# A zero tile on TensorE through the start, mask rows and a second rope by DVE, and decoder loads in two passes, in an attention and feed-forward kernel

## The chip, the cores and the metric

One Trainium2 chip, one core. The metric is the device time of one execution in microseconds (us), as the median of three runs. All tensors are float32 in HBM; scores are taken as bfloat16 parts.

## What is computed

For eight batches of 256 tokens with 128 channels:

```python
y   = clip((x * style[b]) @ W.T * dcoef[b] + bias, -256, 256)   # style, dcoef from cond
q,k = rope(y @ Wq.T + bq), rope(y @ Wk.T + bk); v = y @ Wv.T + bv   # 16 heads of 8
att = softmax(causal(q @ k.T / sqrt(8))) @ v
x   = x + att @ Wo.T + bo
U   = (cond @ W_dec + b_dec).reshape(8, 129, 30)                # decoder
out = x @ (U @ V)[:, :-1] + (U @ V)[:, -1]                      # weights and bias per batch
x   = x + gelu(out @ bin(w1).T + b1) @ bin(w2).T + b2           # signs times mean magnitude
```

## The kernel before

Five engines run programs of their own and meet through semaphores: TensorE (PE), VectorE (DVE), ScalarE (ACT), GpSimd (POOL) and SyncE (SP), which issues most DMAs. The order of each program is written out by hand.

**Front of a batch b.** ACT modulates x (`modulate`), PE multiplies (`y_product`), ACT scales (`demodulate`), DVE clips, PE makes q and k (`qk_product`), ACT takes them out of PSUM (`take_qk`). The rope is two half products with the sine, one with the cosine, and a sum (`rope_sine`, `cosine`, `rope_sum`). ACT makes the first bfloat16 part (`part1`); three more operations split the rest (`split`: REST, a copy, REST again). In the kernel before, DVE does the rope and the split of batch 0; for batch 1 DVE does the sines and the sum and POOL the cosine and the split; from batch 2 on POOL does all of it.

**Stacks.** SP stores the parts to HBM (`store_parts`, four DMAs) and reads them back, spread by head, into the tiles QS and KS (`stack_rows`, eight DMAs of 64 or 128 KB in two halves). There are three pairs of these tiles; batch b uses pair b % 3. Rows 48 and up of each pair hold mask rows, the same for all heads. DVE writes pairs 0 and 1 (`set_rows`, a copy over 128x4096 for QS and one for KS); pair 2 is copied from pair 0 by two DMAs on ACT's queue (`copy_rows`, line 653).

**Scores twice.** For each batch PE makes the scores once for the maxima (`scores_for_max`, 12 units, into the PSUM tiles PSM), which DVE reduces (`reduce_max`, line 989). The negated maxima are turned on PE (`turn_max`), copied by ACT (`take_max`) and put by DMA into two rows of QS (`place_max` on SP; `place_first_max` on ACT for the first half of batch 0). Then PE makes the transposed scores (`scores`, 12 units, into PST), ACT exponentiates (`exponent`), PE multiplies with v (`pv`, lines 440 and 443).

**Steps and ticks.** After the start there are seven steps s = 0 to 6 with twelve ticks each. In step s PE makes the scores of batch s and the scores for the maxima of batch s + 1, the front of batch s + 3 (y at tick 2, q and k at tick 4, v at tick 6) and the tail of batch s - 1 (pv at tick 0, turns, out product). `part1(s + 3)` stands on ACT at tick 11, ahead of `exponent(s, 11)`. SP's program per step is: `place_max(s, 1)`, `stack_rows(s + 2)`, `place_max(s + 1, 0)`, `store_parts(s + 3)`. In step 4 `turn_decoded` follows these: a store of UDEC to HBM, a wait for it to land, and two loads that turn it into UT. Unit 6 of the scores of batch s waits for what `place_max(s, 1)` places.

**Loads.** SP loads the inputs at the start, the decoder's weights (968 KB) and the rest of x (768 KB) last. `load_ffn` on ACT issues MATS, VDEC, W12 and W12N, 1.3 MB in all, together at tick 0 of step 1.

**End.** After the steps come batch 7's scores, `decode_weights` (16 products over 30 rows and two small ones, line 484), o2, hidden and output products, in a list written by hand.

Of the kernel before, what the change touches and what calls it, by code (L numbers as in the profile page):

```python
# [31 lines left out]
P = 128  # L32
B = 8
# [3 lines left out]
H = 16  # L37
# [19 lines left out]
def build(nc, xT, condaff, wvecs, wqkvT, rope, rowsb, wdec, mats, vdec, w12, w12n, zeros2, outT):  # L57
    with ExitStack() as ctx:
# [30 lines left out]
        ROOT = sb("ROOT", [P, 2])  # L89
        UDEC = sb("UDEC", [2 * B, UC])  # L90
# [72 lines left out]
        third_set = sem("third_set")  # L163
# [82 lines left out]
        def _(sp):  # L246
# [8 lines left out]
            sp.dma_start(X[:, 2 * L:], xT[:, 2 * L:]).then_inc(in_x, 16)  # L255

# [53 lines left out]
            for s in range(-3, B + 1):  # L310
# [8 lines left out]
                if s == B - 4:  # L319
                    turn_decoded()  # L320
# [13 lines left out]
        def _(pe):  # L334
            mm = pe.matmul


            pe.wait_ge(in_first, 32)
            mm(PIN[:, 0:B], AFF[:, :], COND[:, :], start=True, stop=True).then_inc(prep_psum, 1)
            pe.wait_ge(prep, 3)  # L340
# [146 lines left out]

            y_product(0)
            qk_product(0)
            y_product(1)  # L490
            decode(0)
            v_product(0)
            qk_product(1)
            y_product(2)
            v_product(1)
            decode(1)
            qk_product(2)
            decode(2)
# [4 lines left out]
            scores_for_max(0, 3)  # L503
            scores_for_max(0, 4)
            scores_for_max(0, 5)
            scores_for_max(0, 6)
            scores_for_max(0, 7)
            scores_for_max(0, 8)
            scores_for_max(0, 9)
# [4 lines left out]
            for s in range(B - 1):  # L514
                front, tail = s + 3 < B, s > 0
                for tick in range(12):
# [4 lines left out]
                    if tick == 6 and tail:  # L521
                        turn_heads(s - 1)
# [11 lines left out]
                    if tick == 6 and front:  # L534
                        v_product(s + 3)
                    if tick == 9 and tail:
                        out_product(s - 1)
                    if tick == 10:
                        turn_max(s + 1, 0)
# [59 lines left out]
            scores(B - 1, 4)  # L599
            o2_product(0)  # L600
            scores(B - 1, 5)
            scores(B - 1, 6)
            turn_heads(B - 2)
            scores(B - 1, 7)
            scores(B - 1, 8)
            out_product(B - 2)
            o2_product(1)
            scores(B - 1, 9)
            scores(B - 1, 10)
            h_product(0, 0)  # L610
            scores(B - 1, 11)
# [5 lines left out]
            h_product(0, 1)  # L617
            h_product(0, 2)
            turn_out(B - 1)
            h_product(0, 3)  # L620
            f_product(0, 0)
# [3 lines left out]
            f_product(0, 1)  # L625
# [4 lines left out]
            f_product(0, 2)  # L630
            f_product(0, 3)
            o2_product(3)
            f_product(1, 0)
            h_product(2, 1)
            f_product(1, 1)
            f_product(1, 2)
            h_product(2, 2)
            h_product(2, 3)
            f_product(1, 3)
            h_product(3, 0)  # L640
            h_product(3, 1)
            h_product(3, 2)
            f_product(2, 0)
            h_product(3, 3)
            f_product(2, 1)
            f_product(2, 2)
            f_product(2, 3)
# [577 lines left out]
```

## Time and profile before

| | |
|---|---|
| median of three runs | 174.82 us (174.20 to 175.29) |
| profiled execution, its own time | 174.84 us |
| its span, first to last instruction | 173.0 us |
| mean granted TensorE clock over the span | 0.961 |
| busy: PE / DVE / ACT / POOL | 146.1 / 110.1 / 102.9 / 59.6 us |

All rows are of this one execution; its time is its span and 1.84 us around it. Engine names: PE is TensorE's matmuls, PEld its weight loads, SPq and ACTq are DMA issues. PEclk 1.00 is 2.4 GHz and 0.50 is 1.2 GHz. "idle before" is the time for which the engine stood just ahead of the instruction, and "<-" what ended that. L12 is line 12.

### The profile page before, as it was taken

How to read it: one execution, taken by the hardware profiler on the slowest of the kernel's cores; microseconds unless marked ns; L12 is line 12 of the kernel's file. 1: busy time of each engine (PE TensorE's matmuls, PEld its weight loads, DVE VectorE, ACT ScalarE, POOL GpSimd, SP SyncE). 2: the span in 40 equal slices, each digit the busy share in tenths (PEclk: the TensorE clock that was granted, in tenths of full speed). 3: DMA queues.
4: the chain of work that ended last, by engine and by line, in shares of the span. 5: the costliest groups of instructions: out<-in, count | busy, mean ns of one | idle time of the engine just before them, and what ended most of it. 6: DMA issues, size and time to landing. Idle time of an engine off the chain costs nothing.

```text
span 173.0 us, 4167 instructions
## 1 busy us (share of the span) xinstructions
PE 146.1 (84%) x1587; PEld 106.7 (62%) x1590; DVE 110.1 (64%) x216; ACT 102.9 (59%) x213; POOL 59.6 (34%) x60
## 2 busy tenths in 40 slices
PE   1579807859979879999989998399999999999992
PEld 1336306448859748958959957378879766454471
DVE  0376765965939876966957958374964582627352
ACT  3243540077939847958949939368946686644600
POOL 7000399242971970773872872400000000000000
PEclk9999996987999999999999999969998799999999
DMA  4999748633858383813632834370000000000303
GB/s 93 236 356 204 177 130 176 146 72 97 179 143 269 112 156 101 166 46 89 148 100 72 164 72 102 85 136 3 6 2 5 3 4 0 0 0 3 118 10 115
DMA packets 14802, 17.71 MB, mean 102 GB/s; under 512 B 2166, under 2 KB 12006, under 8 KB 14612
## 3 DMA queue, kind: packets, MB, share of 16 engines
q1 hardware_dynamic: 14086, 14.82, 34.6%
q10 hardware_dynamic: 696, 2.62, 5.9%
q8 instruction: 13, 0.21, 0.5%
q14 instruction: 7, 0.06, 0.1%
HBM read 10.64 MB, written 5.37 MB: 93 GB/s over the span
## 4 chain that ended last, share of the span: by engine, by line
PE 36%; POOL 22%; issue 12%; DMA 11%; DVE 5%; ACT 5%; SPq 5%; ACTq 1%; POOLq 0%; DVEq 0%
PE PSM L582 6%; POOL RS L887 6%; PE PST L564 4%; POOL REST L901 4%; POOL PARTS L907 4%; PE POUT L440 3%; DMA QS<-NM 3%; DVE MX L989 3%; POOL RC L880 3%; POOL RP L895 3%; PE PIN L551 3%; ACT PARTS L696 3%; DMA parts<-PARTS 2%; POOL PARTS L904 2%; PE PSM L387 2%
## 5 line engine op out<-in xcount | busy, mean ns | idle before, releaser
L989 DVE TENSOR_REDUCE MX<-PSM 128x2 f32<-128x512 f32 (+1 forms) x96 | 61.4, 684 | 25.5 <-PE PSM L387 24.9
L711 ACT ACTIVATE PX<-PST 128x512 f32<-128x512 f32 x96 | 52.1, 593 | 9.9 <-PE PST L418 8.2
L387 PE MATMUL PSM<-KS,QS 128*128 128x128 bf16 x256 | 35.8, 229 | 7.0 <-DMA KS<-parts 6.7
L387 PEld LDWEIGHTS PSM<-KS,QS 128*128 128x128 bf16 x256 | 22.2, 102 | 10.4 <-DMA KS<-parts 8.1
L417 PE MATMUL PST<-QS,KS 128*128 128x128 bf16 x128 | 22.6, 229 | 4.8 <-DMA QS<-NM 4.8
L385 PE MATMUL PSM<-KS,QS 65*128 65x128 bf16 x128 | 22.7, 231 | 0.4 <-DVE MX L989 0.4
L418 PE MATMUL PST<-QS,KS 65*128 65x128 bf16 x128 | 22.6, 229 | 0.0
L440 PE MATMUL POUT<-PX,VA 128*32 128x256 f32 x256 | 20.1, 386 | 2.3 <-ACT PX L711 2.3
L880 POOL TENSOR_TENSOR RC<-QK,ROPE 128x512 f32<-128x512 f32 x7 | 9.4, 1336 | 32.7 <-ACT QK L689 32.7
L417 PEld LDWEIGHTS PST<-QS,KS 128*128 128x128 bf16 x128 | 12.9, 103 | 6.9 <-DMA QS<-NM 5.3
L737 ACT ACTIVATE NM<-PIN 16x256 bf16<-16x256 bf16 x16 | 5.8, 365 | 17.2 <-PE PIN L400 17.1
L887 POOL TENSOR_TENSOR RS<-QK,ROPE 64x512 f32<-64x512 f32 x12 | 15.4, 1280 | 0.9
L418 PEld LDWEIGHTS PST<-QS,KS 65*128 65x128 bf16 x128 | 13.1, 103 | 1.9 <-issue 0.5
L385 PEld LDWEIGHTS PSM<-KS,QS 65*128 65x128 bf16 x128 | 13.1, 104 | 1.7 <-DVE MX L989 0.9
L423 PE MATMUL PST<-QS,KS 128*128 128x128 bf16 x128 | 13.0, 227 | 0.0
L443 PE MATMUL POUT<-PX,VA 128*32 128x128 f32 x256 | 12.9, 273 | 0.0
L830 ACT ACTIVATE PX<-PST,WVEC,ALPHA 128x512 f32<-128x512 f32 x12 | 8.9, 774 | 6.3 <-PE PST L564 6.3
L901 POOL TENSOR_TENSOR REST<-RP,PARTS 128x512 f32<-128x512 f32 x7 | 8.3, 1192 | 11.6 <-ACT PARTS L696 11.6
L443 PEld LDWEIGHTS POUT<-PX,VA 128*32 128x32 f32 x256 | 8.3, 110 | 5.5
L582 PE MATMUL PSM<-PX,SG2F 128*128 128x512 f32 x24 | 11.6, 592 | 0.0
L423 PEld LDWEIGHTS PST<-QS,KS 128*128 128x128 bf16 x128 | 8.9, 102 | 1.6 <-ACT PX L711 0.4
L440 PEld LDWEIGHTS POUT<-PX,VA 128*32 128x32 f32 x256 | 6.2, 109 | 4.8 <-ACT PX L711 3.4
(109 smaller groups left out, 242.2 us busy)
## 6 DMA issues: line engine op xcount, KB each, us to landing
parts<-PARTS SPq DMA_DIRECT2D x32, 128.0 KB, 2.2
KS<-parts SPq DMA_DIRECT2D x16, 128.0 KB, 3.7
QS<-parts SPq DMA_DIRECT2D x16, 128.0 KB, 3.8
QS<-parts SPq DMA_DIRECT2D x16, 64.0 KB, 3.5
KS<-parts SPq DMA_DIRECT2D x16, 64.0 KB, 3.7
PX<-wdec SPq DMA_DIRECT2D x1, 967.5 KB, 8.0
X<-xT SPq DMA_DIRECT2D x1, 768.0 KB, 10.9
outT<-PX SPq DMA_DIRECT2D x3, 256.0 KB, 2.4
```

Source lines behind the costliest of these rows:

```text
L385: mm(out[:, at:at + P], QS[s][0:KST, h, q], KS[s][0:KST, h, 0:P], start=True, stop=True)
L387: m = mm(out[:, at:at + P], QS[s][:, h, q], KS[s][:, h, q], start=True, stop=True)
L417: mm(out[:, i * L:i * L + P], KS[s][:, h, 0:P], QS[s][:, h, 0:P], start=True, stop=True)
L418: m = mm(out[:, i * L + P:(i + 1) * L], KS[s][0:KST, h, 0:P], QS[s][0:KST, h, P:L], start=True, stop=True)
L423: m = mm(out[:, i * P:(i + 1) * P], KS[s][:, h, P:L], QS[s][:, h, P:L], start=True, stop=True)
L440: mm(POUT[32 * j:32 * j + 32, cols:cols + L], values(b, 0, half, g, j), PX[:, px + g, j * L:(j + 1) * L], start=(g == 0), stop=False, skip ...
L443: m = mm(POUT[32 * j:32 * j + 32, cols + P:cols + L], values(b, 1, half, g, j), PX[:, px + 2, (4 * g + j) * P:(4 * g + j + 1) * P], start= ...
L582: m = mm(PF[p % 2][:, :], SG2F[:, n * P:(n + 1) * P], HS[p % 2][:, n, :], start=(n == 0), stop=(n == NF - 1))
L711: nc.scalar.activation(PX[:, 6 * (b % 2) + u // 2, 512 * (u % 2):512 * (u % 2) + 512], PST[(12 * b + u) % 3][:, :], ACT.Exp, scale=float(D ...
L887: pool.tensor_tensor(RS[o:o + 64, :, :], QK[a:a + 64, :, :], ROPE[a:a + 64, 1, :].unsqueeze(1).to_broadcast([64, 2, L]), ALU.mult) \
L901: pool.tensor_tensor(REST[:, :, :], RP[:, b % 2, :, :], PARTS[:, b % 2, 0, :, :], ALU.subtract) \
L989: v.tensor_reduce(MX[:, b % 2, t, h0:h0 + nh], PSM[(12 * b + n) % 3][:, :].rearrange("p (h k) -> p h k", h=nh), AX.X, ALU.max) \
```

## The change

- A tile WARM of 128x512 bfloat16 is set to zero by DVE at the start. PE makes 37 products of it (512 columns each) into POUT, which nobody reads: five ahead of the first product, and the rest between the products of the start, the last one after unit 8 of the scores for the maxima of batch 0.
- `set_rows` is split by side and used for all three pairs; the two DMAs of `copy_rows` go.
- DVE does the cosine and the split of batch 1 too; POOL begins with batch 2.
- At the start, DVE sets QS of pair 0 ahead of `clip(0)`, and does the cosine after the sines; PE has `decode(0)` later (after q and k of batch 1), `decode(2)` after unit 4; ACT has `modulate(2)` ahead of `part1(0)` and `modulate(3)` early.
- `turn_decoded` is split in two: `store_decoded` at the end of step 1, `turn_decoded` (the loads) at the end of step 3.
- MATS is loaded by SP at the start; W12, W12N and VDEC by ACT at tick 8 of steps 1, 2 and 3.
- In the steps: `modulate(s + 4)` at tick 0 (was 7), `signs` at tick 0 of step 5 (was tick 3), `turn_max` and `take_max(s + 1, 0)` at tick 11 (was 10), v at tick 8 or 9 (was 6 or 7), `turn_heads` after unit 6 for the maxima, `out_product` at tick 8 (was 9).
- At the end, `turn_max(7, 1)` ahead of the scores of batch 7, `decode_weights` after their unit 1 (was after unit 0), and another order of h, f and turn products.

```diff
+            sp.dma_start(MATS[:, :], mats).then_inc(in_mats, 16)
...
-                if s < 2:
-                    sp.wait_ge(rows_set, 2 * (s + 1))
-                else:
-                    sp.wait_ge(third_set, 32)
+                if b < SLOTS:
+                    sp.wait_ge(rows_set, 2 * (b + 1))
...
-            def turn_decoded():
+            def store_decoded():
                 sp.wait_ge(dec_sb, N_DEC)
                 sp.dma_start(SCRU, UDEC[:, :]).then_inc(dec_scratch, 16)
+            def turn_decoded():
                 sp.wait_ge(dec_scratch, 16)
...
-                if s == B - 4:
+                if s == 1:
+                    store_decoded()
+                if s == 3:
                     turn_decoded()
...
+            def warm(n):
+                for _ in range(n):
+                    mm(POUT[:, :], WARM[:, 0:P], WARM[:, :], start=True, stop=True)
+            pe.wait_ge(warm_set, 1)
+            warm(5)
             pe.wait_ge(in_first, 32)
             mm(PIN[:, 0:B], AFF[:, :], COND[:, :], start=True, stop=True).then_inc(prep_psum, 1)
+            warm(1)
...
+            warm(6)
             scores_for_max(0, 0)
+            warm(4)
             v_product(2)
             scores_for_max(0, 1)
+            warm(1)
             scores_for_max(0, 2)
+            warm(1)
...
             pv(B - 2, 1, 1)
+            turn_max(B - 1, 1)
             scores(B - 1, 0)
+            scores(B - 1, 1)
             decode_weights()
-            turn_max(B - 1, 1)
-            scores(B - 1, 1)
-            turn_out(B - 2)
             scores(B - 1, 2)
             scores(B - 1, 3)
+            turn_out(B - 2)
...
-            def copy_rows():
-                act.wait_ge(rows_set, 2)
-                act.dma_start(QS[2][MROW + 2:, :, :], QS[0][MROW + 2:, :, :]).then_inc(third_set, 16)
-                act.dma_start(KS[2][MROW:, :, :], KS[0][MROW:, :, :]).then_inc(third_set, 16)
...
+                    if tick == 8 and 0 < s < 4:
+                        load_ffn(s - 1)
...
+            set_rows(0, 0)
             clip(0)
-            set_rows(0)
-            cosine_first()
+            set_rows(0, 1)
+            set_rows(1, 0)
             rope_sine(0, 0)
             rope_sine(0, 1)
+            cosine(0)
             clip(1)
             rope_sum(0)
-            split_first()
+            set_rows(1, 1)
+            split(0)
             rope_sine(1, 0)
+            rope_sine(1, 1)
+            cosine(1)
             clip(2)
-            rope_sine(1, 1)
             rope_sum(1)
-            set_rows(1)
+            set_rows(2, 0)
+            split(1)
+            set_rows(2, 1)
             reduce_max(0, 0)
```

## Rows read from the trace of the kernel before

**Rows 1.** Waits of the whole run: us in total, times, longest

```profile
PE PSM L387 <- DMA KS<-parts: 6.7, 3, 5.1
...
PE PST L417 <- DMA QS<-NM: 4.8, 3, 3.5
...
PE POUT L440 <- ACT PX L711: 2.3, 4, 1.0
```

**Rows 2.** Windows: busy us (instructions) of PE, PEld, DVE, ACT, POOL, then PEclk, DMA share, GB/s

```profile
38.00:39.00 1.00, 1.00 (x12) 1.00 (x10) 0.69 (x1) 0.99 (x2) 0.83 (x3) 0.50 0.21 52
...
112.00:114.00 2.00, 2.00 (x18) 1.64 (x16) 1.24 (x3) 1.14 (x3) 0.82 (x1) 0.59 0.74 209
...
133.00:134.00 1.00, 1.00 (x12) 1.00 (x10) 0.97 (x4) 0.68 (x2) 0.00 (x0) 0.50 0.01 3
```

**Rows 3.** Timeline, PE, two equal decoder products: start us, us, what

```profile
12.00 1.89 PE L475 MATMUL PST<-PX,CONDAFF 128*16 128x512 f32 x2 [1.07 <-DMA PX<-wdec]
...
18.31 1.03 PE L475 MATMUL PST<-PX,CONDAFF 128*16 128x512 f32 x2
```

**Rows 4.** Chain that ended last, in the start: start us, us, what

```profile
18.14 4.13 DMA parts<-PARTS
...
23.59 3.23 DMA KS<-parts
```

**Rows 5.** DMA issues from 0 to 20 us: size each, median us to landing

```profile
KS<-KS ACTq DMA_DIRECT2D x1, 640.0 KB
QS<-QS ACTq DMA_DIRECT2D x1, 624.0 KB
parts<-PARTS SPq DMA_DIRECT2D x4, 128.0 KB, 4.5
```

**Rows 6.** The page's DMA issues, whole run

```profile
parts<-PARTS SPq DMA_DIRECT2D x32, 128.0 KB, 2.2
```

**Rows 7.** Timeline of DVE and POOL: start us, us, what

```profile
20.98 1.22 DVE L953 COPY QS<-ROWSB 128x4096 bf16<-128x4096 bf16 x1
...
22.11 2.18 DVE L953 COPY KS<-ROWSB 128x4096 bf16<-128x4096 bf16 x1
...
23.30 1.47 POOL L904 TENSOR_SCALAR PARTS<-REST 128x512 bf16<-128x512 f32 x1
...
38.09 0.62 POOL L904 TENSOR_SCALAR PARTS<-REST 128x512 bf16<-128x512 f32 x1
```

**Rows 8.** The page's costliest groups: the maxima

```profile
L989 DVE TENSOR_REDUCE MX<-PSM 128x2 f32<-128x512 f32 (+1 forms) x96 | 61.4, 684 | 25.5 <-PE PSM L387 24.9
```

**Rows 9.** Timeline of ACT: q and k taken, once a step

```profile
42.24 0.84 ACT L689 ACTIVATE QK<-PIN,WVEC 128x256 f32<-128x256 f32 x2
...
54.97 0.84 ACT L689 ACTIVATE QK<-PIN,WVEC 128x256 f32<-128x256 f32 x2
...
69.14 0.84 ACT L689 ACTIVATE QK<-PIN,WVEC 128x256 f32<-128x256 f32 x2
...
81.87 0.84 ACT L689 ACTIVATE QK<-PIN,WVEC 128x256 f32<-128x256 f32 x2
...
94.62 0.84 ACT L689 ACTIVATE QK<-PIN,WVEC 128x256 f32<-128x256 f32 x2
```

**Rows 10.** Chain that ended last, from 42 to 66 us

```profile
53.47 3.88 DMA QS<-NM
```

**Rows 11.** Timeline of PE: start us, us, what, [idle before <- releaser]

```profile
62.90 0.40 PE L387 MATMUL PSM<-KS,QS 128*128 128x128 bf16 x4 [1.22 <-DMA KS<-parts]
...
111.13 0.23 PE L417 MATMUL PST<-QS,KS 128*128 128x128 bf16 x1 [3.52 <-DMA QS<-NM]
...
129.85 2.05 PE L484 MATMUL PSM<-VDEC,UT 30*128 30x128 f32 x16
```

**Rows 12.** Chain that ended last, from 98 to 113 us

```profile
105.16 2.60 DMA decoded<-UDEC
...
108.62 0.65 SPq L297
```

More of the change, by code:

```diff
@@ L520, in _ @@
                         qk_product(s + 3)
-                    if tick == 6 and tail:
-                        turn_heads(s - 1)
+                    if tick == 11:
+                        turn_max(s + 1, 0)
                     scores_for_max(s + 1, tick)
@@ L533, in _ @@
                         turn_out(s - 1)
-                    if tick == 6 and front:
+                    if tick == 6 and tail:
+                        turn_heads(s - 1)
+                    if tick == 8 and tail:
+                        out_product(s - 1)
+                    if tick == 8 and front:
                         v_product(s + 3)
[L536 to L539, printed above, removed]
                     scores(s, tick)
@@ L776, in _ @@
             take_qk(0)
-            copy_rows()
             demodulate(1)
+            modulate(2)
             part1(0)
-            modulate(2)
             take_qk(1)
+            demodulate(2)
+            modulate(3)
             take_v(0)
+            part1(1)
             take_decoded(0)
-            demodulate(2)
             take_v(1)
-            part1(1)
             take_decoded(1)
             take_qk(2)
+            take_v(2)
             take_decoded(2)
-            take_v(2)
             take_max(0, 0)
@@ L794, in _ @@
             part1(2)
-            modulate(3)
             for s in range(B - 1):
@@ L798, in _ @@
                 for tick in range(12):
+                    if tick == 0 and s + 4 < B:
+                        modulate(s + 4)
+                    if tick == 0 and s == 5:
+                        signs()
                     if tick == 0 and s == 6:
                         mean_magnitudes()
-                    if tick == 0 and s == 1:
-                        load_ffn()
                     if tick == 0:
@@ L808, in _ @@
                         demodulate(s + 3)
-                    if tick == 3 and s == 5:
-                        signs()
                     if tick == 4 and front:
@@ L814, in _ @@
                         take_heads(s - 1)
-                    if tick == 7 and front:
+                    if tick == 8 and 0 < s < 4:
+                        load_ffn(s - 1)
+                    if tick == 9 and front:
                         take_v(s + 3)
-                    if tick == 7 and s + 4 < B:
-                        modulate(s + 4)
-                    if tick == 10:
+                    if tick == 11:
                         take_max(s + 1, 0)
@@ L835, in _ @@
             take_out(B - 2)
+            exponent(B - 1, 1)
             take_max(B - 1, 1)
-            exponent(B - 1, 1)
             exponent(B - 1, 2)
@@ L908, in split @@
                     .then_inc(part_made, 1)
-            cosine(1)
-            split(1)
             cosine(2)
@@ L959, in clip, with cosine @@
                     .then_inc(y_ready, 1)
-            def cosine_first():
-                dve.wait_ge(in_rope, 16)
-                dve.wait_ge(qk_sb, 2)
+            def cosine(b):
+                if b == 0:
+                    dve.wait_ge(in_rope, 16)
+                dve.wait_ge(qk_sb, 2 * b + 2)
+                wait(dve, rope_ready, b)
                 v.tensor_tensor(RC[:, :, :], QK[:, :, :], ROPE[:, 0, :].unsqueeze(1).to_broadcast([P, 2, L]),
```

91 lines of the change are left out of this document (54 added, 37 removed).

## The prediction

> **What bounds the kernel now.** I read the share of busy time first (PE 146.1 of 173.0 us, the others 110 or less), then PE's waits, then the granted clock, and last the chain of waits and the timelines where these point. From about 41 us on PE has work almost without a gap, so what counts is when the steps begin, what PE still waits for in them, and where its clock is low. The waits name three places [rows 1]: the stacks read back from HBM (6.7 us, most of it one wait of 5.1 ahead of the first maxima), the placed maxima (4.8 us, the longest 3.5), and the exponents ahead of pv (2.3 us in four waits). The clock is at its lower level (1.2 GHz) around 38, 113 and 133 us [rows 2], and each such stretch is some 3.4 us long in the windows around it. It is there in the first 17 us too, though the windows say 1.00 before the first change on record: the same decoder product takes 1.89 us at 12.00 and 1.03 us at 18.31 [rows 3].
>
> The steps have a period of their own. Q and k are taken at 42.24, 54.97, 69.14, 81.87 and 94.62 [rows 9]: 12.73, 14.17, 12.73 and 12.75 us apart. A step of 12.75 us is a loop (q and k taken, POOL's rope, part1, exponent 11, pv, and the products up to the next q and k), in which PE is nearly full as well. The one step of 14.17 has 1.44 us too much.
>
> **The change, part by part.** All sums are made against the profiled execution: 174.84 us, a span of 173.0 with 1.84 around it. The median is 174.82, so the same sum serves for both.
>
> *The start, up to the first maxima.* The parts of batch 0 are made at 16.7 us (DVE), but their stores land only at 18.14 + 4.13 = 22.3 [rows 4]. The four stores take 4.5 us to land against 2.2 over the whole run [rows 5, 6], because they share the queues with the loads and with the two copies of mask rows, 640 + 624 KB [rows 5]. The change drops these copies. Without 1.26 of some 4 MB the loads should be through by 13 to 14 us, and the stores issue back to back. On DVE I count the new order: QS of pair 0 (1.22) ahead of clip(0), which waits for ACT until about 7.6 anyway; two more copies to 10.4, two sines and the cosine (0.69 each) to 12.5, clip, sum to 13.5, a copy to 14.75, the split (0.69 + 0.43 + 0.69) to 16.6. That is where it is now. So the gain is in the landing alone: 16.65 + 0.45 + 2.2 = 19.3 instead of 22.3, three us. The reading back takes what it takes now: its last transfer of the first half lands at 23.59 + 3.23 = 26.8 [rows 4], new 23.8. DVE then has the rope and split of batch 1 and pair 2 in its way: from 16.6 it is 3 x 0.69, clip 0.29, sum 0.69, a copy 1.22, split 1.9, a copy 1.22, so it is free at 24.0; it would reduce from 24.4. The last copy meets POOL's first cosine. A copy beside POOL takes 2.18 us instead of 1.22, and POOL's own operation 1.47 instead of 0.62 [rows 7], so DVE may be free at 25.0 only. I take 24.6, against 27.41 now: **2.8 us**. The ends: nothing, if the slow stores have another cause than traffic, and 3.5, if the faster products of the start help as well.
>
> The Trainium skill (SBUF — State Buffer, section "SBUF: two separate sides") says that DVE and GpSimd share a port pair as an exclusive lock, taken also by a DVE operation with two SBUF inputs against a GpSimd one that reads SBUF. By it, not the copy alone but the split of batch 1 too would queue behind POOL: one POOL operation (1.3 us in the trace) more, and a gain of 1.5 instead of 2.8. The trace agrees for the copy; for the split no row decides.
>
> *The zero products.* 37 of 512 columns. A 128-column product takes 0.058 us of PE at the full clock in the timeline, so one is 0.22 us (0.43 at half), and all 8 to 16 us; nearly all stand where PE waits now. Between the maxima a unit of the batch (4 x 0.058) and a zero product make 0.45 us against 0.63 to 0.68 for one reduction [rows 8], hidden at the full clock; at half they are 0.86 and would not be hidden. Two ahead of y_product(0) may delay it by 0.4, which DVE's copies swallow. What they give: PE is not idle for 5 us ahead of the first maxima (now it is, and is at half clock from 27.0 to 30.3), and not lightly used at 35 to 37, after which it falls again [rows 2]. At the full clock the scores, y and q/k between 37.2 and 42.2 are sooner by about **1.1 us** (y alone 1.17 to 0.65). Bounds: 0, and 1.65, half of the stretch. place_max(0, 1) does not take this back: it is about 39.6 with the new start, while the loop of q and k needs POOL until 44.7. Start and clock together bring the first q and k of the steps from 42.24 to **38.3, 3.9 us sooner**.
>
> *The four loads apart.* In step 1 the 1.3 MB of load_ffn run beside the stores of batch 3 and the placed maxima of batch 1: these take 3.88 us to land [rows 10], and then PE waits 1.22 us for the stacks [rows 11] and 0.60 for the placed rows. The step has 1.44 us too much, and no more can be had, as the loop takes over. Split over steps 1 to 3 at tick 8, when most of the stack's DMAs are issued, a load of 512 KB should collide with little that is due. I take all **1.4 us**; bounds 0 (one such load is enough to delay a stack) and 1.8, the two waits.
>
> *The decoder's round trip.* In step 4 SP stands between 105.16 and 107.8 for the store to land, then issues two loads, and place_max(5, 1) goes out at 108.62 [rows 12]. PE stands for it 3.52 us [rows 11]. New, nothing is between: place_max(5, 1) goes at 105.2, **3.45 us** sooner, and lands as PE gets there. The two passes cost SP 0.46 us in step 1, where it waits for the next maxima anyhow, and 0.85 in step 3 ahead of place_max(4, 1): this lands near 96.0, and unit 6 of the scores is due at 96.28. So nearly nothing, at most 0.5. After the stop the clock is at half for 3.4 us [rows 2]. From unit 6 to pv takes 5.0 us there. At the full clock PE needs 3.3, but DVE with six reductions and the residual about 4.1: **0.9 us**. Together 4.35; bounds 3.0 and 5.2. signs at tick 0 goes into ACT's wait for pv and costs nothing.
>
> *decode_weights one unit later.* The clock falls at 132.7, after three us of pv and 2.05 us of products over 30 rows [rows 11], and the half clock lasts to 136.1 [rows 2], with PE full: up to 1.7 us. In the new order there is one more dense unit between; it may fall or not. I take half, **0.8 us**, bounds 0 and 1.7.
>
> *The rest of the moves* cost nothing that I can find. modulate at tick 0 stands in the 1.7 us for which ACT waits for turn_max. take_max at tick 11 comes some 0.6 us later, ahead of part1 where ACT waits for POOL for 0.8; place_max lands about 1.4 us ahead of its use now, so 0.8 is left. PE's tail has the same products in another order, and each has its input in time by the durations of now. The waits for pv (0.43 a step) stay, as the loop stays.
>
> The sum: 2.8 + 1.1 + 1.4 + 4.35 + 0.8 = 10.45 us. 174.84 - 10.4 = **164.4 us**.
>
> **The rivals.**
>
> *The zero products don't hold the clock* (8 in 100). Then each costs twice as much: warm(6) puts the first maxima 2.3 us later (with the decoder and q/k products at half clock too), warm(4) 0.9 more, and eight single ones 0.2 each 1.7. That is 4.9 against the 2.8 gained, so the start is 2.1 us slower, and the 1.1 is not there. With 1.4, 4.35 and 0.8 gained: 174.84 - 4.45 = 170.4. For it speaks only that no row shows a product of zeros; against it, that the clock rose at 17 us under a mix of products, several of few columns, and stayed up in units of four small products with gaps.
>
> By the Trainium skill (TensorE: Matmul & The Clock Gate, section "What's actually happening") the gate goes by how busy PE has been, not by what it multiplies; by that this rival would be empty, and the start would stay at the sum above.
>
> *The stores are slow by themselves* (15 in 100). Then the first maxima come 2.8 us later than I think, with the clock still held. 164.4 + 2.8 = 167.2. For it: two issues of that time took 1.3 and 1.5 us on SP, where 0.42 is usual. Against it: the DMA engines are 0.9 to 1.1 busy there, and the stores of batch 1 issue in 0.5 us after 25 us.
>
> *The spread loads still collide* (13 in 100): W12 in step 1 meets the second half of a stack, and the 1.4 stays. 165.8.
>
> *Slower than before* (3 in 100): the maxima of the next batch come too late in each step. place_max(s + 1, 0) now needs the twelfth tick. Its margin is 0.8 us by my count; if the ACT order (behind exponent 10, with a load's issue ahead) put it later by more than that, every step would be longer by the rest, since q and k of the step stand behind the scores that wait. From 1.6 us a step beyond the margin, over seven steps 11.2, the change would be slower: 175.6. For that take_max would have to be 2.4 us later than I find; ACT has 1 us of slack at this place, so little speaks for it.
>
> **How the numbers follow.** The forecast case has 58 in 100, the rivals 8, 15, 13 and 3, and 3 are left for things that I don't see, two of them near no change. The range: the best ends (3.5 + 1.65 + 1.8 + 5.2 + 1.7 would be 161.0) are not all met together, so 161.2; upward the forecast's worst ends and the second and third rival are within 169.6, and of the first rival about half. Faster by over 1% (which is about what a measurement of this kernel can tell from no change) 0.95, within 1% 0.02, slower 0.03.
>
> **What would show it.** The first maxima reduced at 24 to 25 us instead of 27.4; stores of batch 0 landed by 19.5; the clock 1.00 from 25 to 41 us; q and k of the steps at 38.3 and then 12.7 to 12.8 apart, four times; no wait over 0.5 us of PE for DMA in steps 1 to 5; the clock full around 107 to 112. I would be wrong if the clock is at half in the maxima of batch 0, if a step is longer than 12.8, or if PE waits for QS<-NM at the start of a step.

## The result and the profile after

The median fell from 175.06 us (174.20 to 176.14, four runs) to **165.89 us** (164.34 to 166.29, four runs): ratio 0.9457, 95% interval 0.9376 to 0.9538. I had 164.4, in a range of 161.2 to 169.6. A second measurement of the same kernel (below) gave 165.33 and a ratio of 0.9373 (0.9317 to 0.9429). Both kernels also run, in some executions, in a slower state at a lower granted clock: a ratio is taken over the fast runs alone, while a median below is over all runs. The profiled execution has a span of 164.5 us instead of 173.0.

q and k, taken once a step, divide the span into parts that can be set beside [rows 9]. Timeline of ACT, the changed kernel (start us, us, what):

```profile
40.14 0.84 ACT L713 ACTIVATE QK<-PIN,WVEC 128x256 f32<-128x256 f32 x2
...
52.87 0.84 ACT L713 ACTIVATE QK<-PIN,WVEC 128x256 f32<-128x256 f32 x2
...
65.60 0.84 ACT L713 ACTIVATE QK<-PIN,WVEC 128x256 f32<-128x256 f32 x2
...
78.45 0.84 ACT L713 ACTIVATE QK<-PIN,WVEC 128x256 f32<-128x256 f32 x2
...
91.19 0.84 ACT L713 ACTIVATE QK<-PIN,WVEC 128x256 f32<-128x256 f32 x2
```

| part of the span | before | after | gained | forecast |
|---|---|---|---|---|
| start to the first q and k | 42.24 | 40.14 | 2.10 | 3.9 |
| first to third (two steps) | 26.90 | 25.46 | 1.44 | 1.4 |
| third to fifth (two steps) | 25.48 | 25.59 | -0.11 | 0 |
| fifth to the end | 78.38 | 73.31 | 5.07 | 5.15 |

In this profile only the start is off. Its chain of waits answers to [rows 4]. The chain that ended last, 0 to 27 us, the changed kernel:

```profile
4.48 9.11 DMA X<-xT
...
14.03 0.62 ACT PARTS L720
...
16.58 1.80 DMA parts<-PARTS
...
19.70 4.03 DMA KS<-parts
```

The store of batch 0 on this chain takes 1.80 us to land instead of 4.13, and all have landed at 18.4 us, 3.9 sooner (forecast 19.3). But then come these rows of DVE and ACT, timeline, the changed kernel:

```profile
24.21 0.69 DVE L1012 TENSOR_REDUCE MX<-PSM 128x4 f32<-128x512 f32 x1 [0.63 <-PE PSM L398]
...
25.74 1.35 DVE L1012 TENSOR_REDUCE MX<-PSM 128x4 f32<-128x512 f32 x2 [0.84 <-PE PSM L398]
...
30.61 0.16 DVE L1021 TENSOR_SCALAR MP<-MX 128x16 bf16<-128x16 f32 x1
...
31.89 1.91 ACTq L768 DMA_DIRECT2D QS<-NM  x2
```

The first reduction is at 24.21 instead of 27.41, 3.20 us sooner (forecast 2.8). The maxima of the first half are ready to split at 30.61 instead of 33.06: only 2.45 are left. The 0.75 lost here goes to the products put between the maxima. The first scores start at 35.31 instead of 37.23, so 1.92 are left. These 0.53 are the issue of the two placed maxima on ACT's queue, 1.91 us instead of 1.39 (see the last section). The stretch from the first scores to q and k gives back 0.18 (4.83 us, 5.01 before), and the sum is the 2.10 of the table. Windows of the clock (busy us of PE, PEld, DVE, ACT, POOL, then PEclk), the changed kernel:

```profile
30.00:32.00 2.00, 2.00 (x19) 0.98 (x16) 1.97 (x6) 0.37 (x1) 0.00 (x0) 1.00 0.88 174
32.00:34.00 2.00, 0.59 (x7) 0.32 (x6) 1.93 (x6) 0.16 (x1) 0.00 (x0) 1.00 0.79 113
34.00:36.00 2.00, 0.82 (x11) 0.69 (x10) 0.40 (x1) 1.98 (x5) 1.07 (x1) 0.90 0.11 32
36.00:38.00 2.00, 2.00 (x15) 1.63 (x13) 1.38 (x2) 1.44 (x3) 1.83 (x3) 0.50 0.50 142
38.00:40.00 2.00, 2.00 (x17) 1.80 (x15) 0.95 (x2) 2.00 (x4) 0.03 (x1) 0.74 0.33 97
```

It is full through the maxima, as it should be, and falls at 35.6, after four us in which PE was busy for 1.4. So most of the 1.1 us that I had put on it is missing here. In the other places of [rows 2] it stays up. Windows, the changed kernel, around the stop and decode_weights of now:

```profile
106.00:108.00 2.00, 2.00 (x35) 1.59 (x36) 2.00 (x5) 1.92 (x5) 0.00 (x0) 1.00 0.36 80
108.00:110.00 2.00, 1.17 (x28) 0.63 (x24) 1.50 (x5) 1.97 (x10) 0.00 (x0) 1.00 0.62 166
...
122.00:124.00 2.00, 1.53 (x19) 1.33 (x16) 0.00 (x0) 0.99 (x3) 0.00 (x0) 1.00 0.01 2
124.00:126.00 2.00, 2.00 (x24) 1.98 (x23) 0.65 (x2) 1.14 (x4) 0.00 (x0) 1.00 0.00 0
```

The waits answer to [rows 1]. Waits of the whole run (us in total, times, longest), the changed kernel:

```profile
PE PSM L398 <- DMA KS<-parts: 3.2, 3, 1.3
...
PE PST L428 <- DMA QS<-NM: 2.1, 4, 1.2
...
PE POUT L451 <- ACT PX L735: 0.7, 1, 0.7
```

The wait of 3.52 us in [rows 11] is now one of 0.28, at 104.24, and a new one of 0.83 for batch 7's stack stands at 109.35.

### The profile page after: what moved, and what is told of

The parts are those of the page before. It is cut to its first block, busy times and chain, and to the rows that moved or that the text cites. A ratio compares the mean times of both kernels' runs of the same rounds, so it can differ in the third digit from the quotient of the medians.

```text
span 164.5 us, 4245 instructions
## 1 busy us (share of the span) xinstructions
PE 148.5 (90%) x1627; PEld 104.8 (64%) x1627; DVE 112.4 (68%) x223; ACT 102.2 (62%) x213; POOL 54.8 (33%) x56
## 4 chain that ended last, share of the span: by engine, by line
PE 33%; POOL 26%; issue 14%; DMA 13%; SPq 5%; ACT 4%; DVE 2%; ACTq 1%; POOLq 0%
POOL RS L910 8%; PE PSM L609 6%; DMA X<-xT 6%; DMA KS<-parts 5%; PE PST L591 5%; POOL REST L924 4%; POOL PARTS L930 4%; POOL RC L903 4%; POOL RP L918 4%; ACT PARTS L720 3%; PE PIN L578 3%; POOL PARTS L927 2%; PE PSM L398 2%; PE PSM L601 2%; PE POUT L451 2%
## 5 line engine op out<-in xcount | busy, mean ns | idle before, releaser
L1012 DVE TENSOR_REDUCE MX<-PSM 128x2 f32<-128x512 f32 (+1 forms) x96 | 61.7, 684 | 20.7 <-PE PSM L398 19.3
L398 PE MATMUL PSM<-KS,QS 128*128 128x128 bf16 x256 | 34.5, 222 | 3.4 <-DMA KS<-parts 3.2
L398 PEld LDWEIGHTS PSM<-KS,QS 128*128 128x128 bf16 x256 | 21.1, 99 | 6.7 <-DMA KS<-parts 4.6
L428 PE MATMUL PST<-QS,KS 128*128 128x128 bf16 x128 | 21.7, 225 | 2.2 <-DMA QS<-NM 2.1
L429 PE MATMUL PST<-QS,KS 65*128 65x128 bf16 x128 | 21.7, 224 | 0.0
L903 POOL TENSOR_TENSOR RC<-QK,ROPE 128x512 f32<-128x512 f32 x6 | 8.5, 1423 | 35.9 <-ACT QK L713 35.9
L428 PEld LDWEIGHTS PST<-QS,KS 128*128 128x128 bf16 x128 | 12.6, 101 | 4.4 <-DMA QS<-NM 3.4
L344 PE MATMUL POUT<-WARM 128*128 128x512 bf16 x37 | 13.1, 446 | 1.2 <-DVE WARM L957 1.2
L429 PEld LDWEIGHTS PST<-QS,KS 65*128 65x128 bf16 x128 | 12.8, 100 | 1.2 <-issue 0.3
L454 PE MATMUL POUT<-PX,VA 128*32 128x128 f32 x256 | 12.8, 273 | 0.0
L434 PE MATMUL PST<-QS,KS 128*128 128x128 bf16 x128 | 12.0, 218 | 0.0
L454 PEld LDWEIGHTS POUT<-PX,VA 128*32 128x32 f32 x256 | 8.3, 110 | 5.5
L924 POOL TENSOR_TENSOR REST<-RP,PARTS 128x512 f32<-128x512 f32 x6 | 7.0, 1161 | 9.9 <-ACT PARTS L720 9.9
L591 PE MATMUL PST<-PX,SG 128*128 128x512 bf16 x36 | 9.2, 379 | 0.0
```

The costliest lines, as they stand in the source:

```text
L398: m = mm(out[:, at:at + P], QS[s][:, h, q], KS[s][:, h, q], start=True, stop=True)
L428: mm(out[:, i * L:i * L + P], KS[s][:, h, 0:P], QS[s][:, h, 0:P], start=True, stop=True)
L429: m = mm(out[:, i * L + P:(i + 1) * L], KS[s][0:KST, h, 0:P], QS[s][0:KST, h, P:L], start=True, stop=True)
L454: m = mm(POUT[32 * j:32 * j + 32, cols + P:cols + L], values(b, 1, half, g, j), PX[:, px + 2, (4 * g + j) * P:(4 * g + j + 1) * P], start= ...
L591: m = mm(PH[n][:, :], SG1[:, n * P:(n + 1) * P], O2P[p % 2][:, k, :], start=(k == 0), stop=(k == 2))
L903: pool.tensor_tensor(RC[:, :, :], QK[:, :, :], ROPE[:, 0, :].unsqueeze(1).to_broadcast([P, 2, L]), ALU.mult).then_inc(rope_cos, 1)
```

## The experiments

Twelve measurements in three groups; in each group the kernel before was timed with them on the same chip. Its median was 176.79, 176.26 and 175.92, with single runs from 171.5 to 178.8; in the first group two of its seven runs took 172.57 and 172.97, and the other five 176.0 to 178.5. So where the kernel before is the one that was edited, the time alone gives no size within that spread, and the mechanism is read from q and k and the timelines of one profile each. Differences between groups are weaker still. "Time" is a median with its lowest and highest run.

### First group: parts of the change

**No zero products.** The changed kernel with `warm` empty and without the memset:

```diff
             def warm(n):
-                for _ in range(n):
-                    mm(POUT[:, :], WARM[:, 0:P], WARM[:, :], start=True, stop=True)
+                pass
```

> The changed kernel without its 37 zero products and without the memset of their tile; all else as changed. Theory 1 (the zero products hold the clock up in the start, and that is worth part of the gain): the clock is at half for some 3 us in the maxima of batch 0, the first q and k of the steps are taken 0.5 to 1.5 us later than the 40.14 of the changed kernel, and the time is near 166.9. Theory 2 (the start is bound by DVE and by the stacks, so TensorE's clock there is worth nothing, and the zero products only take room): q and k within 0.3 us of 40.14 or sooner, time 165.3 to 166.0.

Time 167.09 (166.56 to 167.15), as the first theory had it. But the first q and k were taken at 39.42, 0.7 sooner than with the zero products, because DVE's eight reductions ran from 23.70 without a gap. The maxima were split at 28.71, 1.9 us sooner, and most of that was lost again from there to q and k (10.71 us, 9.53 in the changed kernel), with the clock at half from 33 us on. This execution lost more later. Timeline of PE, this kernel:

```profile
74.95 0.23 PE L426 MATMUL PST<-QS,KS 128*128 128x128 bf16 x1 [1.03 <-DMA QS<-NM]
```

The step that holds this wait is 13.83 us long instead of 12.73. So neither theory stood, and it was run again below.

**The decoder in two passes, alone.** The kernel before, with

```diff
-                if s == B - 4:
-                    turn_decoded()
+                if s == 1:
+                    store_decoded()
+                if s == 3:
+                    turn_decoded()
```

> The kernel before with one edit: the decoder's store at the end of step 1 and its loads at the end of step 3. Theory 1 (the round trip in step 4 stops TensorE for 3.5 us and drops its clock): the wait for QS<-NM of 3.5 us goes, the clock is full from 107 to 116, and the time falls by 4.35 us, to 170.7. Theory 2 (the stop only hid another limit of steps 5 and 6, DVE's maxima): it falls by 3.4 or less, 171.6 or more.

Time 170.29 (169.17 to 171.27), against 176.79 in the group and 175.06 by the first measurement. That is 4.8 to 6.5 us by medians, but only 2.3 to 2.7 against the two quickest runs of the kernel before. Timeline of SP, this kernel:

```profile
103.71 1.60 SPq L268 DMA_DIRECT2D parts<-PARTS  x2
105.36 1.33 SPq L297 DMA_DIRECT2D QS<-NM  x2
```

place_max(5, 1) goes out at 105.36 instead of 108.62 [rows 12], and PE has no wait for QS<-NM from 100 to 112 us. From the fifth q and k (94.80) to the end (167.4) it takes 72.6 us instead of 78.4, 5.8 less. The clock is full at 107 to 116. It is full at 127 to 136 as well, where it fell before with the same order of products. The first theory holds. How much of the 5.8 is the step's own, another profile tells: the kernel before with pair 2 by DVE alone (below) has the stop, but no fall of the clock at the end, and takes 77.3 us for this part. So the two passes give 4.7 (forecast 4.35), and the clock of the end 1.1.

**The loads apart, alone.** The kernel before, with

```diff
+            sp.dma_start(MATS[:, :], mats).then_inc(in_mats, 16)
...
-                    if tick == 0 and s == 1:
-                        load_ffn()
+                    if tick == 8 and 0 < s < 4:
+                        load_ffn(s - 1)
```

> The kernel before with one edit: MATS loaded by SP at the start, W12, W12N and VDEC at tick 8 of steps 1, 2 and 3. Theory 1 (the four loads together delay stores and stacks): the step between the second and third q and k is 12.7 to 12.8 us instead of 14.17, the time falls by 1.4 to 173.6. Theory 2 (the spread loads collide as well): no step gets shorter, the time within 0.4 of before.

Time 173.86 (173.29 to 175.06), inside the spread of the kernel before, so the time decides nothing. Timeline of ACT, this kernel:

```profile
54.98 0.84 ACT L692 ACTIVATE QK<-PIN,WVEC 128x256 f32<-128x256 f32 x2
...
67.88 0.84 ACT L692 ACTIVATE QK<-PIN,WVEC 128x256 f32<-128x256 f32 x2
...
80.94 0.84 ACT L692 ACTIVATE QK<-PIN,WVEC 128x256 f32<-128x256 f32 x2
```

The long step is 12.90 instead of 14.17, and the next one 13.06 instead of 12.73: 1.27 gained, 0.33 given back. In this profile the first theory holds, with a little of the second. The stop of step 4 is still there (3.38 us), and the clock falls after it, but it does not fall at 133 us. So that fall is not fixed to decode_weights either.

**The copies back.** The changed kernel, with pair 2's mask rows by DMA again and without `set_rows(2, ...)`:

```diff
             take_qk(0)
+            copy_rows()
             demodulate(1)
...
-            set_rows(2, 0)
             split(1)
-            set_rows(2, 1)
```

> The changed kernel with pair 2's mask rows copied from pair 0 by two DMAs again (624 and 640 KB on ACT's queue after the first q and k) and not written by DVE. Theory 1 (the copies' traffic delays the rest of x and the stores of batch 0): the stores land 2 to 3 us later than at 18.4, the first reduction at 26.5 to 27.5 instead of 24.2, the time 2 to 3 us more, near 168.3. Theory 2 (the stores were slow for another cause, and DVE's two copies of 1.22 us are what the start pays now): first reduction at 24 or sooner, time within 0.5 of 165.9.

Time 170.65 (168.13 to 174.15), first reduction at 28.08. Timeline of ACT, this kernel:

```profile
17.15 0.51 ACT L705 ACTIVATE XM<-X,STY 128x256 f32<-128x256 f32 x1 [4.35 <-DMA X<-xT]
17.56 0.61 ACT L728 ACTIVATE PARTS<-RP 128x512 bf16<-128x512 f32 x1
```

The first theory holds in size: the two quicker runs, one of them profiled (168.36), are 2.2 to 2.5 us above the 165.89 of the changed kernel, as expected. The other two took 172.94 and 174.15, at a granted clock of 0.97; they have no profile, and they alone raise the median. The first step was the one that I had named only in passing: ACT's `modulate(2)` stands ahead of `part1(0)`, so the rest of x, which now lands at 17.1 instead of 13.6, holds part1 up. The stores go out at 18.2 instead of 14.7 and have landed at 23.1.

### Second group: the start

**The changed kernel once more**, as the reference.

> The changed kernel itself, as the reference for the three others of this call. Both theories: 165.0 to 166.5, first q and k of the steps taken at 40.1.

Time 165.33 (163.82 to 166.29). Its profile is not like the first one. Timeline of ACT, this execution:

```profile
38.81 0.84 ACT L713 ACTIVATE QK<-PIN,WVEC 128x256 f32<-128x256 f32 x2
```

q and k come at 38.81, 1.3 us sooner than in the other execution of the same program. Windows, this execution:

```profile
32.00:34.00 2.00, 0.68 (x6) 0.32 (x6) 1.71 (x5) 0.79 (x2) 0.00 (x0) 1.00 0.09 21
34.00:36.00 2.00, 1.66 (x23) 1.52 (x24) 0.99 (x2) 1.98 (x4) 1.61 (x2) 1.00 0.39 109
36.00:38.00 2.00, 1.14 (x13) 0.76 (x11) 1.00 (x3) 1.99 (x5) 1.32 (x2) 1.00 0.32 91
```

Here the clock did not fall at all. PE is about as lightly used at 32 to 34 (0.68 and 0.59 us), and less lightly at 34 to 36 (1.66 and 0.82). Whether it falls there varies between executions. From the split of the maxima to q and k it takes 8.82 us here and 9.53 in the other, so the difference is 0.7 us; the maxima themselves were 0.6 sooner here.

**No zero products, again.** The same kernel as the first experiment.

> The changed kernel without the zero products, again, now beside the changed kernel on one chip. The first look had q and k at 39.42 against 40.14, though the clock was low from 35 us on, and a wait of 1.03 us for placed maxima in step 3. Theory 1 (zero products between the maxima delay these as much as the clock gives back; net nothing): within 0.5 us of the changed kernel. Theory 2 (they are worth what the medians of two calls said): 1.0 to 1.4 us slower.

Time 166.76 (164.80 to 167.85) against 165.33 in the same group: 1.4 slower, as the medians of 167.09 and 165.89 had said before (1.2), though the ranges overlap, and so do the intervals (ratio 0.9439, 0.9376 to 0.9502). q and k at 39.12. In this execution the clock is at half in the maxima. Windows, this kernel:

```profile
24.00:26.00 2.00, 1.89 (x17) 1.39 (x15) 1.80 (x4) 0.38 (x1) 1.84 (x3) 0.50 0.91 238
```

Theory 2 is the nearer one: the zero products are worth some 1.2 to 1.4 us in the median. The single values of q and k (39.42 and 39.12 without; 40.14 and 38.81 with) don't show where. Nor do the maxima: in the first execution without zero products the clock was 1.00 from 20 to 32 us. What the zero products surely do is bring the full clock sooner in the start. The first decoder product, timeline of PE, the changed kernel and then the two executions without:

```profile
13.93 1.03 PE L486 MATMUL PST<-PX,CONDAFF 128*16 128x512 f32 x2
...
15.12 1.89 PE L484 MATMUL PST<-PX,CONDAFF 128*16 128x512 f32 x2
...
13.94 1.89 PE L484 MATMUL PST<-PX,CONDAFF 128*16 128x512 f32 x2
```

**Fill the wait.** The changed kernel and ten more zero products:

```diff
+                    if s == 0 and tick == 0:
+                        pe.wait_ge(dec_sb, 3)
+                        fill(5)
                     scores_for_max(s + 1, tick)
...
                         turn_max(s, 1)
+                    if s == 0 and tick == 0:
+                        fill(5)
```

> The changed kernel with ten more zero products, into PST[2]: five ahead of the first unit of batch 1's maxima and five ahead of the first scores, where TensorE waits from 32 to 35 us. Theory 1 (the clock falls at 35.4 because TensorE is lightly used from 32 on): it stays full to 40, q and k at 39.1 to 39.4 instead of 40.1, time 0.7 to 1.0 less. Theory 2 (the clock at that place bounds nothing, as the scores wait for ACT and the table load): q and k within 0.2 of 40.1, same time.

Time 167.12 (164.56 to 168.99), ratio 0.9411 (0.9341 to 0.9481) against 0.9373 (0.9317 to 0.9429) for the reference: no gain, and too wide for a loss. The profiled execution was the longest of the six, and in it the clock had fallen earlier, at 24.9 in the maxima, zero products or not (windows 0.73, 0.50 and 0.92 from 24 to 30). But it was full again at 30, and of the wait the trace does tell. Windows, this kernel:

```profile
34.00:36.00 2.00, 1.50 (x12) 0.74 (x11) 1.93 (x6) 0.33 (x1) 0.00 (x0) 1.00 0.01 2
36.00:38.00 2.00, 2.00 (x22) 1.41 (x22) 0.59 (x2) 1.98 (x5) 1.15 (x1) 1.00 0.20 54
...
128.00:130.00 2.00, 2.00 (x12) 1.73 (x10) 0.77 (x4) 1.23 (x3) 0.00 (x0) 0.50 0.01 2
```

The wait is filled, the clock stays, and from the split to q and k it takes 8.82 us (32.44 to 41.26), as where the clock stayed by itself. So theory 1 holds for the stretch, and the gain in time is not shown. The last row is the clock at half behind `decode_weights`, in the new order of the end.

**Lean maxima.** As the one ahead of it, but with no zero product between the units:

```diff
             decode(1)
-            warm(6)
+            warm(3)
+            decode(2)
             scores_for_max(0, 0)
-            warm(4)
             v_product(2)
             scores_for_max(0, 1)
-            warm(1)
             scores_for_max(0, 2)
...
             scores_for_max(0, 4)
-            decode(2)
-            warm(1)
```

> As the kernel that fills the wait, but without the zero products between the maxima of batch 0 (twelve of them) and with decode(2) ahead of unit 0 in place of three of the six there. Theory 1 (the maxima are delayed by what stands between them): second reduction 0.7 to 1.5 us earlier, the maxima of the first half split at 29.2 instead of 30.6, q and k at 38.0 to 38.6, time 1.5 to 2 less than the changed kernel. Theory 2 (without them the clock falls in the maxima and takes it back): q and k at 39.3 or later, time as the changed kernel.

Time 164.15 (163.64 to 167.10), ratio 0.9328 (0.9281 to 0.9375). Timeline of DVE, this kernel:

```profile
23.45 5.06 DVE L1012 TENSOR_REDUCE MX<-PSM 128x4 f32<-128x512 f32 x8
28.42 0.17 DVE L1021 TENSOR_SCALAR MP<-MX 128x16 bf16<-128x16 f32 x1
```

Eight reductions without a gap, 4.97 us from the first to the split instead of 6.40, and q and k at 38.36. The first theory holds for the maxima. The clock did fall, at 28.6, in a place where these units run at DVE's pace, and was full again when the scores came; the time is 1.2 below the reference, with intervals that overlap.

### Third group

**Pair 2 by DVE, alone.** The kernel before, with

```diff
-            copy_rows()
...
             set_rows(1)
+            set_rows(2)
             reduce_max(0, 0)
```

> The kernel before with one edit: no copies by DMA, DVE writes pair 2 as well, behind pair 1 and ahead of the first reduction. Theory 1 (the copies' traffic makes the first stores slow; part1 does not wait for x here): the four stores issue in some 2 us instead of 4.6 and land at 19 to 19.5 instead of 22.3; DVE is free at 26.8 (24.3 and two copies of 1.22), so the first reduction comes at 26.8 to 27 and not at 24, and the time is 0.3 to 0.8 less than before. Theory 2 (the copies matter only through x and part1, as in the changed kernel with the copies back): the stores land at 22 as now, time as before.

Time 175.37 (174.24 to 179.67) against 175.92: no gain, where theory 1 had expected 0.3 to 0.8. The ratio is even 1.0141 (1.0063 to 1.0219), though only three of the seventeen runs of before stand under it. q and k are taken at 44.18, 1.9 us later. Timeline of SP and DVE, this kernel:

```profile
16.10 1.09 SPq L267 DMA_DIRECT2D parts<-PARTS  x2
18.64 0.34 SPq L284 DMA_DIRECT2D QS<-parts  x1
...
24.46 1.63 DVE L944 COPY QS<-ROWSB 128x4096 bf16<-128x4096 bf16 x1
26.02 2.16 DVE L944 COPY KS<-ROWSB 128x4096 bf16<-128x4096 bf16 x1
28.10 4.26 DVE L980 TENSOR_REDUCE MX<-PSM 128x4 f32<-128x512 f32 x7
```

The stores have landed by 18.64 instead of 22.3, with part1 where it was (14.25 and 14.14): it was the two copies that made them slow. Nothing comes of it, because DVE has two copies more ahead of its first reduction, and both run beside POOL, at 1.63 and 2.16 us. The first reduction comes at 28.10, 0.7 later than before. The change itself avoids this: it puts DVE's copies into its waits (ahead of clip(0), beside part1) and takes the rope of batch 1 away from POOL.

**The end in the order of before.** The changed kernel, with the order of PE, ACT and DVE from batch 7's scores on as it was, `decode_weights` after unit 0.

```diff
-            turn_max(B - 1, 1)
             scores(B - 1, 0)
-            scores(B - 1, 1)
             decode_weights()
+            turn_max(B - 1, 1)
+            scores(B - 1, 1)
+            turn_out(B - 2)
             scores(B - 1, 2)
             scores(B - 1, 3)
-            turn_out(B - 2)
```

> The changed kernel with the end (from batch 7's scores on) in the order of before, on TensorE, ScalarE and VectorE. My prediction gave 0.8 us to decode_weights one unit later, through the clock. Theory 1 (the clock's fall at 133 us in one trace is chance, and the order is worth nothing): within 0.5 us of the changed kernel, 165.3 to 165.9. Theory 2 (the old order makes the clock fall): half clock near 125 us, 0.8 to 1.7 us slower.

Time 166.96 (165.87 to 170.61). From the fifth q and k (91.72) to the end (165.1) it takes 73.4 us, against 73.3, and the clock is 1.00 in every window from 106 to 140 us. In this profile theory 1 holds. All the profiles together say the same: with the old order the clock fell there in one of five (the kernel before; not in the decoder, loads and pair 2 kernels, nor here), with the new order in one of nine (the filled wait). The median is 1.1 to 1.6 above the changed kernel's two, which are of other groups, and the single runs overlap; so whether the order costs anything stays open.

**Lean maxima, nothing after.** The changed kernel with 22 zero products, none from unit 0 on, and decode(2) ahead of it:

```diff
             decode(1)
-            warm(6)
+            warm(3)
+            decode(2)
             scores_for_max(0, 0)
-            warm(4)
             v_product(2)
             scores_for_max(0, 1)
-            warm(1)
             scores_for_max(0, 2)
```

> The changed kernel with decode(2) ahead of unit 0 and no zero product from unit 0 on (none between the maxima, none in the wait after them); 22 of 37 are left. Theory 1 (in the maxima they only stand in the way; ahead of them they hold the clock): maxima of the first half split at 28.5 instead of 30, q and k 0.5 to 1.2 sooner, time 164.2 to 164.9. Theory 2 (the ten that fill the wait made the 1.2 us): time as the changed kernel, 165.3 to 165.9.

Time 166.16 (164.61 to 167.34), ratio 0.9447 (0.9384 to 0.9509). The maxima are split at 28.79, nearly as early as in the lean kernel with the fill (28.42), and yet q and k come at 39.58 instead of 38.36. Windows, this kernel:

```profile
30.00:32.00 2.00, 0.36 (x7) 0.19 (x5) 1.91 (x5) 0.04 (x1) 0.00 (x0) 1.00 0.80 201
32.00:34.00 2.00, 0.87 (x10) 0.58 (x9) 0.69 (x1) 1.96 (x5) 0.89 (x1) 0.66 0.04 7
34.00:36.00 2.00, 2.00 (x16) 1.88 (x15) 1.17 (x2) 1.59 (x2) 1.83 (x3) 0.50 0.49 143
```

PE has little to do from 30 to 33, the clock falls at 32.6, and the scores, y and q/k run at half. The two lean kernels differ in the ten products of the wait alone, and by 2.0 us in the median, with intervals that just don't overlap (0.9281 to 0.9375 and 0.9384 to 0.9509). They are of two groups, and in the changed kernel the same fill gave no gain in time. So theory 2 is the nearer one: the sooner maxima need the fill to be worth anything, but it rests on this one comparison.

**Lean maxima and tick 10.** The lean kernel with the fill, and `turn_max` and `take_max(s + 1, 0)` at tick 10 as before:

```diff
-                    if tick == 11:
+                    if tick == 10:
                         turn_max(s + 1, 0)
...
-                    if tick == 11:
+                    if tick == 10:
                         take_max(s + 1, 0)
```

> The kernel with lean maxima and the filled wait, and with turn_max and take_max of the next batch at tick 10 again. The traces of the changed kernel show waits of 0.2 to 1.2 us for QS<-NM at the start of steps, which a slower rival of the prediction named. Theory 1 (tick 11 is late by a little in some steps): these waits at steps 1 to 6 go, and the time falls by 0.3 to 0.8 against 164.15. Theory 2 (these waits are DMA latency that varies, or are hidden in the loop of q and k): same time.

Time 164.94 (163.49 to 166.04), against 164.15 at tick 11. Waits of PE, this kernel:

```profile
PE PIN L415 <- ACT VA L727: 1.8, 5, 0.4
...
PE PST L432 <- DMA QS<-NM: 1.0, 3, 0.4
```

Some waits for QS<-NM are left, and a new one has come, 0.4 us in each of five steps: turn_max must wait for v to leave the same PSUM tile, and v is taken at tick 9 now. This new wait lies inside the loop of q and k, for three of the four steps are 12.72 us long with it. The waits for QS<-NM at the head of a step do not lie inside it: here one of 0.25 us stands in a step of 13.03, in the lean kernel at tick 11 one of 0.48 in a step of 13.27. So theory 1 fails, as these waits don't go with tick 10, and of theory 2 the half stands that they vary by execution. This profile has the clock full from start to end and q and k at 37.92, the soonest of all (forecast 38.3).

No kernel here is clearly better than the changed one; the lean one with the fill (164.15, the lowest median of the twelve) is the candidate.

## Why the prediction was right, and where a step failed

- *The bound.* Right. The loop of 12.75 us stayed: 12.73, 12.73, 12.85, 12.74. But I wrote that its waits for pv (0.43 a step) stay, and they went (0.7 us in one wait are left), and the loop was no shorter.
- *A sign that I had set, and that was seen.* I would be wrong, I wrote, if a step is longer than 12.8 us or if PE waits for QS<-NM at the start of one. In nine of the ten profiles of the changed kernel and its variants one of the four steps is longer, by 0.1 to 1.1 us (12.85, 13.83, 13.06, 13.12, 13.29, 13.27, 13.44, 13.34, 13.03). In seven of them PE waits for QS<-NM at the head of step 2 or 3, and the step is longer by that wait: 1.03 us and 1.10, 0.65 and 0.71, 0.55 and 0.61, 0.48 and 0.54, 0.31 and 0.38 in five of them, for example. The forecast had these waits at nothing. Why the placed maxima land late in one step was not tested; the loads at tick 8 are a suspect.
- *The start, stores and DVE.* Right in mechanism and size up to the first reduction (3.2 against 2.8; the stores 18.4 against 19.3), and the cause is shown from both sides: with the copies back the stores land at 23.1, with the copies alone gone at 18.6. QS of pair 0 ahead of clip(0) cost nothing: the copy is over at 7.2, and the clip comes at 7.85 instead of 7.59 because y_product starts 0.4 later, behind zero products. What failed is the step from there: that the whole chain of reductions moves by the same 2.8, because a unit and a zero product (0.45 us) are hidden behind one reduction (0.63 to 0.68). One alone is, but warm(4) with v_product(2) (1.53 us from the first reduction to the second, 1.39 before) and decode(2) with its neighbours (a gap of 0.53) are not. The lean kernel shows it: from the first reduction to the split 4.97 us, against 6.40 in the changed kernel and 5.65 before. A second term was put at nothing without a word: the issue of the placed maxima on ACT's queue, 0.52 us longer without the copies (last section). Of the 3.2 us these two leave 1.9.
- *The exclusive lock.* The copy of pair 2's KS ran beside POOL's first cosine at 22.35, as I expected, but there DVE took 1.22 us and POOL 2.16 instead of 1.28: the loser was POOL. The stretch of DVE that I had allowed for (free at 25.0) came in the kernel with pair 2 by DVE alone, 1.63 and 2.16. The Trainium skill (SBUF — State Buffer, section "SBUF: two separate sides") says that whichever starts first holds the pair for its whole instruction; the first case agrees. The split of batch 1 met no POOL operation, so it cost nothing here.
- *The clock at 37 to 41 us.* Of the single terms this one was mis-sized most: 1.1 us forecast, 0.2 in the first profile (from the first scores to q and k 4.83 us, 5.01 before), and 0.9 where the clock stays up (0.2 and the 0.7 above). The zero products end at unit 8, and the wait after the maxima is not covered. In two other profiles (the changed kernel again, and lean with tick 10) it stayed full, with q and k at 38.81 and 37.92. So it was a term with a chance, and I had put it in whole.
- *The loads apart.* Right in the first profile, 1.44 us, but that is the upper end: alone it was 1.27 - 0.33, and with the longer steps above it is less in most executions. The long step of the kernel before varies too, 14.17, 13.98 and 13.38 us in three profiles. The rival that the spread loads still collide is not ruled out.
- *The decoder and the end.* 5.07 against 5.15 together. The decoder's two passes are worth 4.7 (forecast 4.35), shown alone. That decode_weights one unit later keeps the clock up is not confirmed: a fall came in one profile of five with the old order and in one of nine with the new. I had 0.8 us for it; the fall happened to be in the profile that I reckoned from, and that part of the agreement is luck. New waits took 0.7 back: this part takes 73.3 us, and 72.6 in the kernel before with the decoder's passes alone.
- *The rivals.* Zeros do raise the clock: the same decoder product takes 1.03 us at 13.9 with them and 1.89 without. That they hold it through the maxima is less sure: it was 1.00 from 24 to 32 us in both profiles of the changed kernel, but it fell at 24.9 in the one with the filled wait, and without zeros it was full there in one profile and at half in the other. The slow stores had no other cause. The late maxima of the slower rival do appear, in single steps and not in each.
- *The whole.* The median is 1.5 us above the forecast. The start explains it, 2.10 us gained instead of 3.9; with the second execution's q and k at 38.81 it would be 3.4.

## What to carry to other kernels

A DMA that copies on-chip rows for convenience competes with the transfers that the first critical chain waits for; look at its bytes beside theirs, and at which engine has a wait long enough to write the rows instead. Products that only keep the clock up belong where TensorE waits for something else, right up to the moment at which dense work begins, and not between products whose consumer is already the bound; the traces here bear this out, the times only in part. A forecast that counts a low clock seen in one profile should first see it in a second. A round trip through HBM on the queue that also carries per-step transfers should be cut into its two halves, each issued when the one before has long landed.

## What I had not expected of the hardware

- Two executions of one program differ by a whole clock stretch: with PE busy for 0.59 and 0.68 us in the same 2 us, and for 0.82 and 1.66 in the next 2, it fell in one and stayed in the other.
- The issue of two small DMAs (QS<-NM on ACT's queue) took 1.91 us in the changed kernel and 1.39 before; the first of the two took 1.24 instead of 0.70. The experiments settle with what this goes. Timeline of ACT, the kernel before without the copies, then the changed kernel with the copies back:

```profile
35.13 1.91 ACTq L736 DMA_DIRECT2D QS<-NM  x2
...
35.75 1.39 ACTq L776 DMA_DIRECT2D QS<-NM  x2
```

It is 1.39 or 1.40 in all four profiles that have the two copies, and 1.90 or 1.91 in all ten that have not. Without the copies this DMA is the first on ACT's queue, and with them the first one is a copy, which takes 1.41 us against 0.59 for the second. So it seems that the first issue on this queue costs some 0.5 us more; dropping the copies moved it onto the chain of the start.
- SP's own issue of a store took 0.43 us in a quiet stretch and up to 1.5 while the copies ran: 1.98 and 2.66 us for the two pairs before, 0.91 and 1.08 after, and 0.91 and 1.09 in the kernel before with the copies alone gone.
